# First FFN, attention and last FFN of a layer: three blocks in a row, or one block that works on three neighbouring sequences

## The diff under test

The loops are unrolled, and the three blocks become one, `dense_tail`. In round b every engine does attention on sequence b, the first FFN on sequences b+2 and b+3, and the last FFN on sequence b-1, in one fixed program order. Eleven kinds of matmul results share five PSUM banks in that order (`Fills`: a bank is claimed once its previous content was read); the running sums have two banks instead of four. Normalisation is `x * rstd + shift` on ScalarE; the shift is made on GpSimd, behind the power. GpSimd also adds the experts' partial sums (but for sequence 0) and carries the state. The sum of `before` and `inside` is made in PSUM by two matmuls instead of on VectorE. The integers are cast on ScalarE.

```diff
+            return ctx.enter_context(nc.sbuf_tensor(f"tail_{n}", shape, dt))
...
+        part = [[sb(f"part{p}{k}", [P, TILES, P]) for k in range(CHAINS)] for p in range(2)]
+        norm, ffn = {}, {}
+        for s in ("f0", "f1", "at"):
+            w = norm[s] = Bag()
+            w.stats, w.mv = sb(f"{s}_stats", [P, TILES, 6]), sb(f"{s}_mv", [P, TILES, 2])
+            w.var, w.negmean, w.rstd, w.shift = (sb(f"{s}_{n}", [P, TILES]) for n in ("var", "negmean", "rstd", "shift"))
+            w.xn, w.xT = sb(f"{s}_xn", [P, TILES, P]), sb(f"{s}_xT", [P, SEQ])
+            w.var_ready, w.rstd_ready, w.normed, w.xT_ready = (
+                sem(f"{s}_{n}") for n in ("var_ready", "rstd_ready", "normed", "xT_ready"))
+        for s in ("f0", "f1"):
+            f = ffn[s] = Bag()
+            f.sil, f.h = [sb(f"{s}_sil{k}", [P, SEQ]) for k in range(2)], sb(f"{s}_h", [P, HM, SEQ])
+            f.sil_ready, f.h_ready, f.updated = (sem(f"{s}_{n}") for n in ("sil_ready", "h_ready", "updated"))
...
+        inside = [sb(f"inside{k}", [P, P]) for k in range(2)]
         grown = sb("grown", [P, P])
+        state = [sb(f"state{k}", [P, P]) for k in range(1, TILES)]
         yT = [sb(f"yT{k}", [P, P]) for k in range(2)]
+        banks = [bank(f"fill{k}") for k in range(5)]
+        sums_up = [bank(f"sums_up{m}") for m in range(2)]
+        last_up = bank("last_up")
         yT_up, out_up = last_up[:, 0:P], last_up[:, P:2 * P]
...
+        def emptied(kind, b, k):
+
+            what, _, s = kind.partition("_")
+            if what == "turn":
+                return norm[s].xT_ready, b + 1
+            if what == "gate":
+                return ffn[s].sil_ready, b * HM + k + 1
+            if what == "up":
+                return ffn[s].h_ready, b * HM + k + 1
+            if what == "down":
+                return ffn[s].updated, b + 1
+            if what == "grow":
+                return masked, b * (TILES - 1) + k + 1
+            return (tile_kept, b * TILES + k + 1) if what == "tile" else (qT_ready, b + 1)
+
+        fills = Fills(banks, list(tail_fill_order()), emptied)
...
+        @block.sync
+        def _(sp):
+            rows = out.rearrange("(a p) c -> p a c", p=P)
+
+            def load(b):
+                if b >= 2:
+                    sp.wait_ge(joined, b - 1)
+                for k in range(CHAINS):
+                    sp.dma_start(part[b % 2][k][:, :, :],
+                                 before.sums[k][0:T, :].rearrange("(a p) c -> p a c", p=P)[:, tiles(b), :]
+                                 ).then_inc(landed[b % 2], 16)
+
+            for b in range(5):
+                load(b)
+            for b in range(SEQS):
+                if b + 5 < SEQS:
+                    load(b + 5)
+                sp.wait_ge(ffn["f1"].updated, b + 1)
+                sp.dma_start(rows[:, tiles(b), :], x[:, tiles(b), :]).then_inc(written, 16)
+            sp.wait_ge(written, 16 * SEQS)
...
+            def inverse_root(s, b):
+                w = norm[s]
+                pool.wait_ge(w.var_ready, b + 1)
+                if b:
+                    pool.wait_ge(w.normed, b)
+                    pool.sem_inc(passed, 1)
+                root_links.link(pool.tensor_tensor(w.rstd[:, :], w.var[:, :], c.minus_half[:, :], ALU.pow))
+                pool.tensor_tensor(w.shift[:, :], w.negmean[:, :], w.rstd[:, :], ALU.mult).then_inc(w.rstd_ready, 1)
+
+            def join(b):
+                pool.wait_ge(landed[b % 2], 16 * CHAINS * (b // 2 + 1))
+                xs = x[:, tiles(b), :]
+                part_links.link(pool.tensor_tensor(xs, xs, part[b % 2][0][:, :, :], ALU.add))
+                pool.tensor_tensor(xs, xs, part[b % 2][1][:, :, :], ALU.add).then_inc(joined, 1)
...
+            def advance(b, k):
+                g = b * (TILES - 1) + k
+                pool.wait_ge(masked, g + 1)
+                if k:
+                    pool.wait_ge(state_ready, g)
+                    pool.sem_inc(passed, 1)
+                    pool.tensor_tensor(state[k][:, :], state[k - 1][:, :], grown[:, :], ALU.add).then_inc(state_ready, 1)
+                else:
+                    pool.tensor_copy(state[0][:, :], grown[:, :]).then_inc(state_ready, 1)
...
+                if now:
+                    outer(b, 1)
+                    advance(b, 0)
+                    add_bias(b, 2)
+                    outer(b, 2)
+                    add_bias(b, 3)
+                if back:
+                    inverse_root("f1", b - 1)
+                if now:
+                    advance(b, 1)
+                if b + 3 < SEQS:
+                    join(b + 3)
+                if now:
+                    outer(b, 3)
+                    advance(b, 2)
+                if b + 3 < SEQS:
+                    inverse_root("f0", b + 3)
+                if nxt:
+                    add_out_bias(b + 1)
+                    add_bias(b + 1, 0)
+                    outer(b + 1, 0)
+                    add_bias(b + 1, 1)
+                if b + 2 < SEQS:
+                    inverse_root("at", b + 2)
...
+            def widen_half(s, b, m, what):
+                up = fills.claim(pe, (f"{what}_{s}", b, m))
+                if m == 0:
+                    pe.wait_ge(norm[s].xT_ready, b + 1)
+                pe.matmul(up[:, :], gate_w[what][:, tile(m)], norm[s].xT[:, :], start=True, stop=True).then_inc(filled, 1)
...
+            def running_sums(b, k):
+                n = b * TILES + k
                 pe.wait_ge(vk_ready, n + 1)
+                sides = vk[n % 2][:, :, :, :].rearrange("p h v n -> p (h v n)")
                 for m in range(2):
+                    if n:
+                        pe.wait_ge(weighted_ready, 2 * n - 1 + m)
+                    pe.matmul(sums_up[m][:, :], c.upto[:, :], sides[:, m * 512:(m + 1) * 512], start=True, stop=True
+                              ).then_inc(summed, 1)
...
+            def turn_y(b, k):
+                n = b * TILES + k
+                if n:
+                    pe.wait_ge(x_done, n)
+                if k:
+                    pe.wait_ge(state_ready, b * (TILES - 1) + k)
+                    pe.wait_ge(qT_ready, b + 1)
+                    pe.matmul(yT_up, state[k - 1][:, :], qT[b % 2][:, tile(k)], start=True, stop=False)
+                pe.wait_ge(inside_ready, n + 1)
+                pe.matmul(yT_up, inside[n % 2][:, :], c.ident[:, :], start=(k == 0), stop=True).then_inc(yT_turned, 1)
...
+            for b in range(SEQS + 1):
+                now, nxt, back = b < SEQS, b + 1 < SEQS, b >= 1
+                ahead, soon = b + 2 < SEQS, b + 3 < SEQS
+                if now:
+                    grow(b, 0)
+                    project(b, 2)
+                    project(b, 3)
+                if ahead:
+                    widen("f0", b + 2, 1)
+                if now:
+                    running_sums(b, 1)
+                if ahead:
+                    widen_half("f0", b + 2, 2, "gate")
+                if now:
+                    turn_y(b, 0)
+                if ahead:
+                    widen_half("f0", b + 2, 2, "up")
+                if now:
+                    project_out(b, 0)
+                    grow(b, 1)
+                if ahead:
+                    narrow("f0", b + 2)
+                if now:
+                    running_sums(b, 2)
+                if back:
+                    turn("f1", b - 1)
+                if now:
+                    turn_y(b, 1)
+                if back:
+                    widen("f1", b - 1, 0)
+                if now:
+                    project_out(b, 1)
+                    grow(b, 2)
+                if back:
+                    widen("f1", b - 1, 1)
+                if now:
+                    running_sums(b, 3)
+                if back:
+                    widen_half("f1", b - 1, 2, "gate")
+                if now:
+                    turn_y(b, 2)
+                if back:
+                    widen_half("f1", b - 1, 2, "up")
+                if now:
+                    project_out(b, 2)
+                if nxt:
+                    turn("at", b + 1)
+                    project(b + 1, 0)
+                    project_q(b + 1)
+                    project(b + 1, 1)
+                if back:
+                    narrow("f1", b - 1)
+                if now:
+                    turn_y(b, 3)
+                if soon:
+                    turn("f0", b + 3)
+                if now:
+                    project_out(b, 3)
+                if soon:
+                    widen("f0", b + 3, 0)
+                if nxt:
+                    running_sums(b + 1, 0)
...
+            def normalise(s, b):
+                w = norm[s]
+                act.wait_ge(w.rstd_ready, b + 1)
+                if b:
+                    act.wait_ge(filled, fills.filled(("turn_" + s, b - 1, 0)))
+                for k in range(TILES):
+                    last = act.activation(w.xn[:, k, :], x[:, b * TILES + k, :], ACT.Identity,
```

(267 more changed lines are left out.)

434 lines of the change are left out of this document (120 added, 314 removed).

## The computation

```python
def ffn(x):                       # w_gate, w_up: 384 x 128; w_down: 128 x 384; integers / 127
    h = silu(x @ wg.T) * (x @ wu.T)
    return h @ wd.T

def attention(x):                 # H = 16 heads of 8
    Q, K, V = split_heads(x @ Wq.T + bq), split_heads(x @ Wk.T + bk), split_heads(x @ Wv.T + bv)
    Z = einsum('bhsp,bhsn->bhspn', V, K)
    Y = einsum('bhtn,bhtpn->bhtp', Q, cumsum(Z, axis=2))
    return merge_heads(Y) @ Wo.T + bo

x = x + 0.5 * ffn(layernorm(x))
x = x + attention(layernorm(x))
x = x + 0.5 * ffn(layernorm(x))
```

## Baseline

| | |
|---|---|
| time, median of 3 runs | 1283.7 us (1283.01 to 1284.46) |
| the profiled execution: its own time | 1280.94 us |
| its span | 1279.2 us |
| busy over the span: TensorE, VectorE, ScalarE, GpSimd | 824.7, 724.4, 373.4, 675.2 us |
| the stretch of the three steps, from 916.40 us on | 362.8 us |
| busy in that stretch: TensorE, VectorE, ScalarE, GpSimd | 285.36, 249.24, 73.10, 126.67 us |

### Profiler output for the unedited kernel

One profiled execution on the slowest core, in us unless ns is written; L12 is line 12 of the kernel. 1 busy time (PEld: TensorE's weight loads), 2 busy tenths in 40 slices (PEclk: granted clock), 3 DMA queues, 4 the chain that ended last, 5 costly groups with the idle time before them and its releaser, 6 DMA issues. The chain is left out here.

```text
span 1279.2 us, 15147 instructions
## 1 busy us (share of the span) xinstructions
PE 824.7 (64%) x4480; PEld 524.3 (41%) x4484; DVE 724.4 (57%) x2407; ACT 373.4 (29%) x823; POOL 675.2 (53%) x663
## 2 busy tenths in 40 slices
PE   3325655552688887887733655555199777878697
PEld 3313333321465565555622333333155443434355
DVE  5875434311466667687555543422275299898552
ACT  3311111111566676747611111111022112221121
POOL 4437888884344554547433788888310366574110
PEclk9998676666799998989755766665599798898799
DMA  7125545543100000000011444444320000000001
GB/s 239 48 71 136 110 97 104 113 101 62 33 1 25 6 21 26 26 9 17 9 25 49 78 89 81 83 76 70 78 66 0 1 1 0 1 0 0 9 25 34
DMA packets 84365, 64.65 MB, mean 51 GB/s; under 512 B 16961, under 2 KB 81345, under 8 KB 84289
## 3 DMA queue, kind: packets, MB, share of 16 engines
q1 hardware_dynamic: 59424, 42.69, 11.4%
q0 software_dynamic: 24576, 20.99, 10.7%
q10 hardware_dynamic: 288, 0.07, 0.0%
HBM read 38.09 MB, written 25.62 MB: 50 GB/s over the span
## 5 line engine op out<-in xcount | busy, mean ns | idle before, releaser
L742 POOL DMA_INDIRECT sums<-moe_y,moe_rows x128 | 208.2, 1627 | 46.0 <-issue 30.4
L725 POOL DMA_INDIRECT moe_xg<-table,moe_rows x128 | 128.1, 1001 | 61.0 <-issue 31.2
L824 DVE TENSOR_TENSOR moe_h<-moe_bank,moe_sil 128x128 f32<-128x128 f32 x64 | 18.6, 291 | 174.4 <-ACT moe_sil L984 174.4
L878 PE MATMUL moe_bank<-ident,moe_xg 128*128 128x128 f32 x128 | 38.5, 397 | 120.9 <-DMA moe_xg<-table,moe_rows 120.7
L953 ACT ACTIVATE moe_xgT<-moe_bank 128x256 f32<-128x256 f32 x64 | 24.6, 384 | 241.4 <-PE moe_bank L878 241.4
L117 POOL TENSOR_TENSOR ffn_norm_rstd<-ffn_norm_var,minus_half 128x4 f32<-128x4 f32 x16 | 16.2, 1010 | 126.7 <-DVE ffn_norm_var L110 126.7
L831 DVE TENSOR_SCALAR moe_y<-moe_bank,moe_xg 128x128 f32<-128x128 f32 x128 | 40.3, 347 | 74.9 <-PE moe_bank L937 65.9
L1930 PE MATMUL att_sums_up<-att_vk,upto 128*128 128x512 f32 x128 | 73.9, 707 | 11.5 <-DVE att_weighted L2038 10.6
L1226 POOL TENSOR_TENSOR ssm_rms<-ssm_ms,minus_half 128x1 f32<-128x1 f32 x32 | 21.8, 682 | 100.0 <-DVE ssm_ms L1710 100.0
L917 PE MATMUL moe_bank<-moe_xgT,moe_w 128*64 128x128 f32 x512 | 58.9, 369 | 22.7 <-ACT moe_xgT L953 22.7
L878 PEld LDWEIGHTS moe_bank<-ident,moe_xg 128*128 128x128 f32 x128 | 16.9, 185 | 135.3 <-DMA moe_xg<-table,moe_rows 134.1
(11 more groups left out here) (264 smaller groups left out, 2179.7 us busy)
## 6 DMA issues: line engine op xcount, KB each, us to landing
moe_w<-in_w SPq DMA_DIRECT2D x64, 192.0 KB, 2.5
sums<-zeros SPq DMA_DIRECT2D x44, 192.0 KB, 2.7
table<-route_xn SPq DMA_DIRECT2D x16, 256.0 KB, 2.4
ssm_part<-sums SPq DMA_DIRECT2D x16, 256.0 KB, 3.5
ffn_part<-sums SPq DMA_DIRECT2D x16, 256.0 KB, 3.1
table<-route_score SPq DMA_DIRECT2D x8, 256.0 KB, 2.5
moe_xg<-table,moe_rows POOLq DMA_INDIRECT x128, 2.7
sums<-moe_y,moe_rows POOLq DMA_INDIRECT x128, 3.4
```

The source lines that it names most:

```text
L725: pool.indirect_dma_start(xg[p][k][:, :], None, moe.table[:, :], bass.IndirectOffsetOnAxis(ap=rows[:, e:e + 1], axis=0)).then_inc(gathered ...
L742: pool.indirect_dma_start(moe.sums[k][:, :], bass.IndirectOffsetOnAxis(ap=rows[:, e:e + 1], axis=0), y[r % 2][k][:, :], None, compute_op=A ...
L878: last = pe.transpose(gathered_up[:, k * P:(k + 1) * P], xg[p][k][:, 0:P], c.ident[:, :])
```

## Timing with the edit

The kernel now needs 3.7% less time.

| | before | after |
|---|---|---|
| median of the runs made together | 1283.36 us (1282.2 to 1284.46, 4 runs) | 1232.99 us (1229.97 to 1238.87, 4 runs) |
| profiled execution, its span | 1280.94 us, 1279.2 us | 1233.33 us, 1231.5 us |
| from 916.40 us to the end | 362.8 us | 315.1 us |
| TensorE busy there, granted clock | 285.36 us, 0.89 | 265.50 us, 0.95 |
| VectorE, ScalarE, GpSimd busy there | 249.24, 73.10, 126.67 us | 174.28, 107.72, 158.68 us |

The ratio of the times is 0.963, 95% interval 0.9603 to 0.9657: 50.4 us less by the medians. The first 916.40 us hardly differ (TensorE busy 539.3 and 541.2 us), so the whole difference lies in the three steps, where the profiled executions differ by 47.7 us. TensorE's busy time there fell by 19.9 us and its idle time from 77.4 us (362.8 - 285.4) to 49.6 us (315.1 - 265.5).

What follows compares the result with a forecast made beforehand. TensorE's work, 277 us, was taken as the limit; with 9% idle 305, with start 8 and last FFN 12 325 instead of 362.8, less 5 of gain for coupling: 33 us saved, 1251 us, 8 in 10 between 1237 and 1266.

Steps and rivals of the forecast that it cites:

- block by block, what sets the pace: In the three blocks before: TensorE limits both FFNs (busy 72.0 of 87.0, 68.3 of 79.2 us), VectorE attention (143.5 of 161.5).
- normalisation cost 36.4 us, mostly delay, and it disappears: VectorE's normalisation in attention: 1196 ns an instruction against 340 in the FFN, mostly delay beside GpSimd, gone after the change.
- the waits on it should mostly be hidden by other sequences: TensorE's 25.9 us idle waiting for normalisation, in and before attention, should mostly be covered by other sequences' work.
- TensorE's work is 277 us at full clock: TensorE in the merged block: FFN passes 136 us at full clock plus attention 141, partly at lower clock; now the limit.
- idle time 28 + 8 + 12 + 5 us: Merged block beyond TensorE's work: about 9% idle (to 305 us), start 8, unshared last FFN with output 12, coupling 5.
- The 9%: TensorE's idle share in the merged block, taken to be as in the FFNs, raising 277 us to 305.
- the 5 us for coupling: Loss in the merged block from in-order engines coupled through five shared PSUM banks and one pair of sum banks.
- The way to the other side: Attention tiles' round trips between FFN steps stall TensorE 1.2 us more each, clock 0.8: 1290 us; slower given 0.04.

## Review

### Why the prediction was right in direction and too small

The prediction was 1251 us, range 1237 to 1266; measured were 1232.99 us. The sign and the two sources named in it (delayed normalisation, waits and block ends) were right. The gain was 50.4 us instead of 33, and the time lies below the range.

**The main cause of the measured gain** is that attention no longer pays for normalisation delayed on VectorE, where an instruction could stand behind GpSimd's 1.95 us product: 1196 ns on average instead of 340, with TensorE waiting 25.9 us in all and running at a lower clock after such waits. Moving normalisation to ScalarE alone, in three blocks with unrolled loops, gave 1248.74 us against 1281.28 us: 32.5 of the 50 us, all of it inside attention. Unrolling alone gave nothing that can be measured (ratio 0.9983, interval 0.9966 to 1.0). It was the delay and not the load: with four undelayed instructions of 0.28 us put back on VectorE for each of six sequences, at the same place in attention, the time was 1247.52 us. Their result was read by nobody, so an undelayed normalisation that TensorE waits for is the one case not run.

**Merging the three steps** brought the rest on top: 1248.74 to 1232.99 us by the medians, and about 12 us by the two ratios to the kernel before (0.9727 and 0.963). TensorE's busy time was then already down (267.5 us in three blocks with ScalarE's normalisation, 265.5 merged); merging cut its idle time, from 64.0 us to 49.6. Merging also hides the delays: merged, with normalisation left on VectorE, the kernel took 1249.57 us, 32 us less than before, and TensorE waited 3.0 us for attention's normalisation instead of 25.9. So the two parts overlap, each about 32 us alone and 50 us together, and either could be called the first. In that order normalisation on ScalarE adds 16.6 us on top, and part of those is no delay but one wait of VectorE for a late inverse root in the last rounds, described below.

**Step "block by block, what sets the pace".** It named TensorE in the FFNs and VectorE in attention. TensorE in the FFNs fits: they took about the same time (87.0 and 78.9 us) with normalisation taken off VectorE. VectorE's 89% in attention was partly waiting for GpSimd and counted as busy, since a delayed instruction shows as a long one: its 32 normalise instructions show 36.4 us, and at 0.34 us each they would be 10.9.

**Step "normalisation cost 36.4 us, mostly delay, and it disappears".** Right: 1196 ns an instruction in attention against 340 in the FFN, with one seen to end together with GpSimd's product, and undelayed instructions in its place cost nothing. The prediction had no term of its own for it; it went into the sum only through TensorE's time.

**Step "the waits on it should mostly be hidden by other sequences".** Right: TensorE's 25.9 us before the transposes of attention's normalised tiles became 3.9 us.

**Step "TensorE's work is 277 us at full clock" is the term that was mis-sized.** Measured were 265.5 us, and these 11.5 us are most of the 15 us by which the sum missed (330 us put, 315.1 us measured). The part that was off is attention's, put at 141 us, only 4 us below the 145.0 us busy in the trace (8.1 + 127.1 + 9.8). In three blocks with normalisation on ScalarE attention's three stretches show 126.8 us (6.88 + 117.84 + 2.08), so 14 us were too many. The FFNs, put at 136 us, still show 140.7 us there (71.36 + 69.33). In the merged kernel itself only sums over groups of matmuls tell the two apart; they exceed the busy time, since matmuls overlap. Attention's fell from 167.7 us to 145.2, the FFNs' from 161.7 to 156.7. The busy time of before had been stretched by the clock: the 128 matmuls of the running sums took 707 ns each before and 600 after. A granted clock of 0.89, 0.56 and 0.59 in those stretches had been read, and a discount of 3% taken where 13% were due. As an estimate from the same rows, busy time times granted clock gives 123.5 us for attention's three stretches and 256 us for all five, nearer to the 126.8 and 265.5 us measured, and too low in both.

**Step "idle time 28 + 8 + 12 + 5 us".** That makes 53 us; measured were 49.6. The 9% is not what the windows of the FFNs show, 17% and 14%. It comes out only without the start and the end: from TensorE's first matmul at 923.07 us and up to its last, at 1274.3 us, the two FFNs idle 10% and 8%. The start took 7.4 us (TensorE's first transpose at 923.8 us), as put. The last FFN with its normalisation stood alone, as foreseen. The idle time lies 14.0 us in the first 41.6 us, 20.4 us in the long stretch of 227 us (9%) and 15.2 us in the last 46.5 us. No row sets the 5 us for coupling apart, so that the total is near is partly luck.

**The way to the other side** was a stalled round trip of each attention tile with a lower clock behind it. It did not come with this program order, but its mechanism is real: in the merged block with undelayed instructions put on VectorE in place of normalisation, its wait for an inverse root, placed ahead of the weighing in the last rounds, cost 12 us (1245.58 us), and with that group of instructions behind the weighing the time was 1233.82 us.

### What to carry to other kernels

Where VectorE works beside long GpSimd instructions, compare the mean duration of one form between stages; 1196 ns against 340 for the same work was delay here and not load, and moving that work to ScalarE, though it took 486 ns there, gave 32.5 us. A schedule that gives TensorE other work to do hides such a delay as well. Correct a stage's TensorE time by its granted clock before it becomes a bound: a stage that waits shows busy time that the new schedule won't have. In a merged in-order program a late input harms through what stands behind it; here it did so in the rounds at the end, where the first FFN's work had run out.

### What the runs showed of the hardware

- The delay by GpSimd hits even the smallest VectorE `tensor_scalar`. In the changed kernel the negated means (128x4) took 0.17 us at the least, but 0.67 to 1.80 us in 8 of 24 instructions. Here it is 1.02 us, with GpSimd's product running from 1159.91 to 1161.86 us:

```profile
1159.91 1.95 POOL L1738 TENSOR_TENSOR tail_vk<-tail_qkv 128x1024 f32<-128x1024 f32 x1 [0.20 <-POOL tail_qkv L1721]
...
1160.88 1.02 DVE L2074 TENSOR_SCALAR tail_f_negmean<-tail_f_mv 128x4 f32<-128x4 f32 x1
...
1161.80 0.15 DVE L2075 TENSOR_SCALAR tail_f_var<-tail_f_mv 128x4 f32<-128x4 f32 x1
```

- Batch statistics (235 to 296 ns) and the reduction of 1024 elements (1.20 to 1.22 us) were not delayed in any of these kernels. For the reduction the Trainium skill, page "SBUF — State Buffer", section "Who interferes with whom", states the same: it never contends with GpSimd on this chip.
- After an idle time of 4.4 us TensorE's clock had fallen: in the merged kernel with undelayed instructions on VectorE in place of normalisation, the running sums' matmuls between 1157 and 1172 us took 592 ns before it and up to 1194 ns after, which is the step from 2.4 to 1.2 GHz. The granted clock from 1157 to 1180 us was 0.85, and 1.00 once the wait was gone.
- Normalisation on ScalarE, from SBUF with a scale and a bias per partition, took 486 ns for 128x128; a copy of the same size out of PSUM took 273 ns.
